# Gate and up products of a mixture-of-experts block with the weights stationary

**Trace summary.** The page is one execution under the profiler, slowest core; times in us unless marked ns, Lnnn a source line. Parts: engine busy times, 40 slices in busy tenths (PEclk is TensorE's granted clock), DMA queues, the critical chain, the costliest instruction groups (busy, mean ns, idle before and its releaser), DMA issues.

```text
span 1939.5 us, 29781 instructions; the slowest of 8 cores (1892.8 to 1939.5 us)
## 1 busy us (share of the span) xinstructions
PE 1702.7 (88%) x9802; PEld 840.6 (43%) x9802; DVE 571.0 (29%) x1335; ACT 488.9 (25%) x785; POOL 756.9 (39%) x736
## 2 busy tenths in 40 slices
PE   3566899998889799999998998989999898999997
PEld 1223455555444344444444443434444343444443
DVE  2333555555562133122222221212212121222221
ACT  1122666677452111111111111111111111111111
POOL 0000444444000003300356565656656565566650
PEclk8778999999999899999999999999999999999999
DMA  9320399202974813224689869797798959872211
GB/s 180 97 87 1 55 109 110 34 2 89 320 257 80 158 33 34 34 35 87 120 152 168 132 104 166 134 165 136 111 169 160 156 84 171 145 119 35 27 19 32
DMA packets 98313, 208.58 MB, mean 108 GB/s; under 512 B 70510, under 2 KB 70638, under 8 KB 89984
## 3 DMA queue, kind: packets, MB, share of 16 engines
q0 software_dynamic: 80896, 171.75, 53.9%
q1 hardware_dynamic: 17280, 34.93, 5.7%
HBM read 2024.89 MB, written 54.07 MB: 1072 GB/s over the span
## 4 chain that ended last, share of the span: by engine, by line
PE 54%; DMA 11%; issue 5%; DVE 2%; another core or an unknown queue 2%; ACT 2%; POOL 0%; POOLq 0%; DVEq 0%; ACTq 0%; SPq 0%
PE ps L692 17%; PE ps L671 16%; PE ps L696 14%; DMA W<-gu,ring 8%; PE ps L640 2%; DMA out<-yb 2%; PE ps L580 1%; PE ps L630 1%; DMA out<-x 1%; ACT hb L1100 1%; PE ps L541 1%; PE ps L447 1%; DVE hT L993 1%; PE ps L524 0%
## 5 line engine op out<-in xcount | busy, mean ns | idle before, releaser
L692 PE MATMUL ps<-W,xTb 128*128 (+1 forms) x1760 | 436.2, 393 | 49.3 <-issue 29.7
L1011 DVE TENSOR_TENSOR hb<-hb,ps 128x512 bf16<-128x512 bf16 x220 | 151.3, 688 | 1004.8 <-ACT hb L1100 532.0
L696 PE MATMUL ps<-W,xTb 128*128 (+1 forms) x1760 | 418.4, 380 | 0.2 <-issue 0.2
L671 PE MATMUL ps<-W,hT 128*128 (+1 forms) x1760 | 399.7, 380 | 3.1 <-DMA W<-dn,ring 2.5
L421 POOL DMA_INDIRECT W<-gu,ring x304 | 303.1, 997 | 224.1 <-PE ps L696 88.7
L1100 ACT ACTIVATE hb<-ps 128x512 bf16<-128x512 f32 x220 | 131.4, 597 | 744.1 <-PE ps L640 503.4
L692 PEld LDWEIGHTS ps<-W,xTb 128*128 128x128 bf16 x1760 | 172.3, 100 | 245.3 <-issue 78.3
L696 PEld LDWEIGHTS ps<-W,xTb 128*128 128x128 bf16 x1760 | 173.5, 99 | 213.5 <-issue 10.5
L671 PEld LDWEIGHTS ps<-W,hT 128*128 128x128 bf16 x1760 | 168.2, 98 | 185.9 <-issue 6.8
L431 POOL DMA_INDIRECT W<-dn,ring x152 | 151.3, 995 | 143.7 <-PE ps L671 113.6
L1063 ACT ACTIVATE pT<-ps,negm 128x512 bf16<-128x512 f32 (+1 forms) x288 | 183.3, 666 | 85.8 <-PE ps L524 52.3
(11 more groups left out here) (166 smaller groups left out, 1346.3 us busy)
## 6 DMA issues: line engine op xcount, KB each, us to landing
xt<-x SPq DMA_DIRECT2D x16, 512.0 KB, 5.1
xw<-x SPq DMA_DIRECT2D x16, 512.0 KB, 8.3
sgu<-gu POOLq DMA_DIRECT2D x2, 4096.0 KB, 62.5
W<-sgu POOLq DMA_DIRECT2D x4, 2048.0 KB, 22.0
out<-x SPq DMA_DIRECT2D x16, 512.0 KB, 9.9
out<-yb POOLq DMA_DIRECT2D x16, 512.0 KB
W<-gu POOLq DMA_DIRECT2D x4, 2048.0 KB, 39.0
W<-gu,ring POOLq DMA_INDIRECT x304
```

Source lines behind the costliest of these rows:

```text
L671: mm = e.matmul(ps[5 + half][:, :], hT[c % 3][:, q * 128:(q + 1) * 128], wslice(32768 + c * 4096 + q * 1024 + half * 512, 512), start=c == ...
L692: mm = e.matmul(ps[(c % 2) * 2][:, :], xT[:, kc * 128:(kc + 1) * 128], wslice(c * 8192 + kc * 1024, 512), start=kc == 0, stop=kc == 7)
L696: mm = e.matmul(ps[(c % 2) * 2 + 1][:, :], xT[:, kc * 128:(kc + 1) * 128], wslice(c * 8192 + kc * 1024 + 512, 512), start=kc == 0, stop=kc ...
L1011: e.tensor_mul(hb[:, :], hb[:, :], ps[(c % 2) * 2 + 1][:, :]).then_inc(s_h, 1)
```

**Starting point.**

| | value |
|---|---|
| median of three runs | 1941.7 us |
| profiled execution, its own time | 1941.3 us |
| its span, slowest core | 1939.5 us (cores 1892.8 to 1939.5) |
| TensorE matmul busy | 1702.7 us, 88%, 9802 matmuls |
| TensorE weight loads busy | 840.6 us, 43% |
| VectorE, ScalarE, GpSimd busy | 29%, 25%, 39% |
| mean granted clock, slowest core | 0.957 of full speed |

**Task.**

```python
def _L0_attn_ref(x, w_aq, w_ak, w_av, w_ao):      # 8 heads of 128
    q = _rope(einsum('btm,mhd->bthd', x, w_aq)); k = _rope(einsum('btm,mhd->bthd', x, w_ak))
    v = einsum('btm,mhd->bthd', x, w_av)
    s = einsum('bihd,bjhd->bhij', q, k) / 128     # causal mask, softmax
    return einsum('bihd,hdm->bim', einsum('bhij,bjhd->bihd', softmax(s), v), w_ao)

def _L0_ffn_ref(x, router_w, experts_bias, w1, w3, w2, sw1, sw3, sw2):
    D, H, E, K, S = (1024, 2048, 8, 2, 1)
    shared_out = (silu(xf @ sw1) * (xf @ sw3)) @ sw2
    logits = xf @ router_w.T + experts_bias
    rw, sel = top_k(logits, K); rw = softmax(rw)
    cw = (one_hot(sel, E) * rw[..., None]).sum(axis=1)
    moe_out = einsum('te,teh,ehd->td', cw, silu(xf @ w1) * (xf @ w3), w2)
    return moe_out + shared_out

x = x + _L0_attn_ref(_layernorm(x), ...)
x = x + _L0_ffn_ref(_layernorm(x), ...)
```

**Change tried.** Gate and up: each weight tile of 128 x 128 is the stationary operand and the 128 tokens of xT move, so the products come out transposed, and silu and the product with up write hT at once. The transposes of h, their copies and their two semaphores go; hT has four buffers.

```diff
-    hb = at("hb", WK + 6144, [128, 512], BF16)
-    hT = [at(f"hT{i}", WK + 7168 + 1024 * i, [128, 512], BF16) for i in range(3)]
+    hT = [at(f"hT{i}", WK + 6144 + 1024 * i, [128, 512], BF16) for i in range(4)]
...
-                for kc in range(KC):
-                    mm = e.matmul(ps[(c % 2) * 2][:, :], xT[:, kc * 128:(kc + 1) * 128],
-                                  wslice(c * 8192 + kc * 1024, 512), start=kc == 0, stop=kc == 7)
+                for q in range(4):
+                    for kc in range(KC):
+                        mm = e.matmul(ps[(c % 2) * 2][:, q * 128:(q + 1) * 128],
+                                      wslice(c * 8192 + kc * 1024 + q * 128, 128),
+                                      xT[:, kc * 128:(kc + 1) * 128],
+                                      start=q == 0 and kc == 0, stop=q == 3 and kc == 7)
                 mm.then_inc(s_g, 1)
...                                    (up: the same, + 512, into ps[(c % 2) * 2 + 1])
-                if c >= 1:
-                    h_transpose(i, c - 1)
...
             down(0)
-            h_transpose(i, 3)
             down(1)
...
-                if n:
-                    e.wait_ge(s_ht, n)
-                e.activation(hb[:, :], ps[(c % 2) * 2][:, :], AF.Silu).then_inc(s_si, 1)
+                if i:
+                    e.wait_ge(s_d, 4 * i - 3 + c)
+                e.activation(hT[c][:, :], ps[(c % 2) * 2][:, :], AF.Silu).then_inc(s_si, 1)
...
-                e.tensor_mul(hb[:, :], hb[:, :], ps[(c % 2) * 2 + 1][:, :]).then_inc(s_h, 1)
-                if c >= 1:
-                    ht_copy(i, c - 1)
+                e.tensor_mul(hT[c][:, :], hT[c][:, :], ps[(c % 2) * 2 + 1][:, :]).then_inc(s_h, 1)
+                if i == 0:
+                    top_two(c)
+                if i == 3:
+                    slots(c)
+                if i == 4 and c < 2:
+                    slots(4 + c)
+                if i == 6:
+                    plan(c)
+                if i == 7 and c < 2:
+                    plan(4 + c)
```

```diff
-    xn = [at(f"xn{i}", 98560 + 16384 + 2048 * i, [128, DM], BF16) for i in range(2)]
+    xn = [at(f"xn{i}", 98560 + 16384 + 2048 * i, [128, DM], BF16) for i in range(4)]
...
+        e.wait_ge(s_xn, 2)
         e.dma_start(out=wqs[:, :], in_=d_wq).then_inc(s_wq, 16)
+        e.wait_ge(s_xn, 4)
         e.dma_start(out=wks[:, :], in_=d_wk).then_inc(s_wk, 16)
...
         def ring_fill(b):
-            if b >= 2:
+            if b >= 3:
...
-                        e.wait_ge(s_gl[k][s], 16 * (b - 1))
+                        e.wait_ge(s_gl[k][s], 16 * (b - 2))
```

More of the change, by code:

```diff
@@ L183, in build_nc @@
     pen = at("pen", WK + 15552, [128, 40], F32)
-    ring = [at(f"ring{i}", WK + 15712 + 64 * i, [128, 16], U32) for i in range(2)]
+    ring = [at(f"ring{i}", WK + (15712, 15776, 16000)[i], [128, 16], U32) for i in range(3)]
     poff = at("poff", WK + 15840, [1, 40], I32)
@@ L258, in build_nc @@
     s_g, s_u, s_si, s_h = S("g_mm"), S("u_mm"), S("silu"), S("h")
-    s_ht, s_hT, s_d, s_y, s_ac = S("h_tr"), S("hT"), S("down_quarter"), S("y_evict"), S("acc")
+    s_d, s_y, s_ac = S("down_quarter"), S("y_evict"), S("acc")
     CONST_ID = cbf[:, 0:128]
@@ L288, in sync_program @@
             e.dma_start(out=xt[t % 4][:, :], in_=x_t[t]).then_inc(s_x[t % 4], 16)
-            if t == 3:
+            if t == 8:
                 e.dma_start(out=csn[:, :], in_=d_csn).then_inc(s_csn, 16)
@@ L423, in gpsimd_program @@
                             in_offset=bass.IndirectOffsetOnAxis(
-                                ap=ring[b % 2][:, s * 8 + GU_COL[k]:s * 8 + GU_COL[k] + 1], axis=0),
+                                ap=ring[b % 3][:, s * 8 + GU_COL[k]:s * 8 + GU_COL[k] + 1], axis=0),
                             bounds_check=NX * 512 - 1, oob_is_err=False).then_inc(s_gl[k][s], 16)
@@ L433, in gpsimd_program @@
                             in_offset=bass.IndirectOffsetOnAxis(
-                                ap=ring[b % 2][:, s * 8 + DN_COL[k]:s * 8 + DN_COL[k] + 1], axis=0),
+                                ap=ring[b % 3][:, s * 8 + DN_COL[k]:s * 8 + DN_COL[k] + 1], axis=0),
                             bounds_check=NX * 256 - 1, oob_is_err=False).then_inc(s_dl[k][s], 16)
@@ L478, in tensor_program @@
                     tr = e.transpose(psb[t % 2][:, kc * 128:(kc + 1) * 128],
-                                     xn[t % 2][:, kc * 128:(kc + 1) * 128], CONST_ID)
+                                     xn[t % 4][:, kc * 128:(kc + 1) * 128], CONST_ID)
                 tr.then_inc(s_tr, 1)
@@ L632, in x_block @@
             tr.then_inc(s_xt, 1)
-        def h_transpose(i, c):
-            n = 4 * i + c
-            e.wait_ge(s_h, n + 1)
-            if n:
[L638 to L642, removed]
         x_block(0)
@@ L665, in down @@
                         e.wait_ge(s_dl[c // 2][1], 16 * (b + 1))
-                e.wait_ge(s_hT, 4 * i + c + 1)
+                e.wait_ge(s_h, 4 * i + c + 1)
                 if c == 0 and i:
@@ L670, in down @@
                     for half in range(2):
-                        mm = e.matmul(ps[5 + half][:, :], hT[c % 3][:, q * 128:(q + 1) * 128],
+                        mm = e.matmul(ps[5 + half][:, :], hT[c][:, q * 128:(q + 1) * 128],
                                       wslice(32768 + c * 4096 + q * 1024 + half * 512, 512),
@@ L690, in tensor_program @@
                     e.wait_ge(s_x2, 2 * NTT)
-                for kc in range(KC):
-                    mm = e.matmul(ps[(c % 2) * 2][:, :], xT[:, kc * 128:(kc + 1) * 128],
-                                  wslice(c * 8192 + kc * 1024, 512), start=kc == 0, stop=kc == 7)
-                mm.then_inc(s_g, 1)
-                for kc in range(KC):
-                    mm = e.matmul(ps[(c % 2) * 2 + 1][:, :], xT[:, kc * 128:(kc + 1) * 128],
-                                  wslice(c * 8192 + kc * 1024 + 512, 512), start=kc == 0, stop=kc == 7)
+                for q in range(4):
[4 more added lines that the diff above has]
+                                      start=q == 0 and kc == 0, stop=q == 3 and kc == 7)
+                mm.then_inc(s_g, 1)
+                for q in range(4):
+                    for kc in range(KC):
+                        mm = e.matmul(ps[(c % 2) * 2 + 1][:, q * 128:(q + 1) * 128],
+                                      wslice(c * 8192 + kc * 1024 + 512 + q * 128, 128),
+                                      xT[:, kc * 128:(kc + 1) * 128],
+                                      start=q == 0 and kc == 0, stop=q == 3 and kc == 7)
                 mm.then_inc(s_u, 1)
-                if c >= 1:
-                    h_transpose(i, c - 1)
             if i + 1 < NBLK:
@@ L774, in o_evict @@
                   ps[4][:, 0:258].rearrange("p (i d) -> p i d", d=129)]
-            for a in range(2):
-                own(e.reciprocal(rl[a][:, 0:2].rearrange("p (i d) -> p i d", d=1),
-                                 o2[a][:, :, 128:129]))
+            e.reciprocal(rl[0][:, 0:2].rearrange("p (i d) -> p i d", d=1), o2[0][:, :, 128:129])
+            own(e.reciprocal(rl[1][:, 0:2].rearrange("p (i d) -> p i d", d=1), o2[1][:, :, 128:129]))
             if j >= 2:
@@ L791, in ot_copy @@
                           psb[7][:, 0:512]).then_inc(s_rc, 1)
-        for t in range(NTT + 3):
+        for t in range(NTT + 4):
             if t < NTT:
@@ L800, in vector_program @@
                 v = t - 2
+                e.wait_ge(s_tr, v + 1)
+                e.tensor_copy(xnT[:, :].rearrange("p (c m) -> p c m", m=T)[:, :, v * 128:(v + 1) * 128],
+                              psb[v % 2][:, :].rearrange("p (c m) -> p c m", m=128)).then_inc(s_xnT, 1)
+            if t < NTT:
+                norm_coeffs(0, t)
+            if 3 <= t <= NTT + 2:
+                v = t - 3
                 e.wait_ge(s_v, 2 * v + 2)
@@ L804, in vector_program @@
                               ).then_inc(s_vd, 1)
[L805 to L814, removed]
-            if t >= 6 and (t - 6) % 4 == 0:
-                norm_max((t - 6) // 2)
-                norm_max((t - 6) // 2 + 1)
+            if t >= 6 and (t - 6) % 4 == 0:
+                rope_mul((t - 6) // 2)
+                rope_mul((t - 6) // 2 + 1)
+            if t >= 7 and (t - 7) % 4 == 0:
+                norm_max((t - 7) // 2)
+                norm_max((t - 7) // 2 + 1)
         for n in range(NS + 5):
@@ L872, in vector_program, with top_two @@
         x_tile(0)
[L873 to L886, removed]
+        def top_two(part):
+            if part == 0:
+                own(e.reduce_max(one(m1a), by8(lg), axis=AX.X))
+                own(e.tensor_tensor(by8(km1), by8(lg), wide(m1a), ALU.is_equal))
+                own(e.tensor_mul(by8(ra), by8(km1), row8(e8)))
+                own(e.reduce_max(one(idv), by8(ra), axis=AX.X))
+            elif part == 1:
+                own(e.tensor_tensor(by8(km1), by8(ra), wide(idv), ALU.is_equal))
+                own(e.tensor_scalar_mul(ra[:, :], km1[:, :], -3e38))
```

(110 more changed lines are left out.)

**Outcome.** The edit cost 28.9% of the run time.

The kernel went from 1946.05 us to 2506.33 us (medians of five runs each): ratio 1.289, 95% interval 1.277 to 1.300.

What follows compares the result with a forecast made beforehand. TensorE was taken to set the time from the block stage on. 1942 - 30 (shared blocks) + 540 (routed blocks) - 15 (first norm, routing) + 30 (clock, instructions) = 2467 us; predicted 2465 us, 8 times in 10 between 2260 and 2650.

Steps and rivals of the forecast that it cites:

- The pace of routed products: 39 routed blocks: 0.12 us per gate or up product behind its register operation, 38.4 us a block, +13.8 us each, +540 us.
- The pace of 128-column products at constant addresses: 16 shared blocks: each gate or up product costs what a transpose costs, 0.057 us, so 256 take 14.6 us.
- Shared blocks: With the transposes of h gone, each gains perhaps 2 us of its 23, about 30 us over 16 blocks.
- First norm and spread routing: These parts of the change act once each and together save 15 us.
- Lower clock and more instructions: A half-busy TensorE may get the lower clock, hurting down products; with more instructions to fetch, 30 us added.
- The strongest way out: Register operations run beside matmuls, routed blocks gain like shared ones, about 1850 us; faster by over 2% was given 0.10.

**Why the prediction was right, and where a step missed.**

**The main cause.** The kernel got 29% slower because each gate and up product of the 39 routed blocks has a register operation of TensorE's sequencer ahead of it. Such a product needs an address of its own, a register plus a constant, and with that sum ahead of each, weight load and matmul come only every 0.133 us. A product with 512 moving columns lasts 0.215 us and hides this; one with 128 columns lasts 0.056 us and doesn't. On core 3 the 38 routed blocks between equal points went from 24.75 to 39.57 us each, +563 us of +561 us in all; the other parts nearly cancel.

How far this is shown: with the addresses made constants, so that the operations went and all products stayed, cores 4 to 7 fell from 2464 to 1854 us. With the weights still at constants and one register operation per product put back on the other operand, they rose to 2445 us. With a register in the same operand's address but eight operations in a block, they took 1860 us. In the kernel before, with its 512-column products, taking the operations out changed nothing: 1903 against 1906 us. It is neither the orientation alone nor the register in the address, but an operation ahead of every narrow product. With constants alone and with eight operations there is one execution each; the 2445 us came out as 2448 us in a second one. How the 0.077 us beyond 0.056 us divide between the operation, listed with 46 ns, and the rest is not shown.

Step by step:

- **The pace of routed products.** The forecast took 0.12 us for operation, load and matmul from two bursts that the sequencer had made while running ahead, and 38.4 us for a block. The mechanism was right. Measured: 0.133 us and 39.6 us; the pace was 10% low and the block 3%, as the first of its eight groups of 32 products took only 2.38 us, with part of its operations done during the down products. The increase by block was put at 13.8 us and was 14.8 us, for 39 blocks 580 us where the forecast had 540.
- **The pace of 128-column products at constant addresses.** Read off the transposes as 0.057 us, measured as 1.79 us / 32 = 0.056 us. The Trainium skill, "TensorE: Matmul & The Clock Gate", section "Wait — 56ns, not 53.3ns?", has 55 to 56 ns for this, and the trace agrees. Its section "Back-to-back issue gap" gives about 81 ns for a stream of load and matmul pairs with 128 columns, and about 131 ns with 512; here such pairs, without a register operation, ran at 56 ns, and with 512 columns at 215 ns, and the measurement decides.
- **Shared blocks: the step that missed.** "With the transposes gone a shared block gains perhaps 2 us of its 23, about 30 us over 16 blocks." An undisturbed shared block gained 0.41 us (22.06 to 21.65 us): 256 products of 0.056 us are 14.3 us where 64 of 0.215 us were 13.8 us, which gives back half of the transposes' 0.9 us; and the 23 us were a routed block's. The forecast's own terms gave less than 2 us too: 14.6 - 13.8 us lost on the products, 0.9 us of transposes and some 0.8 us of their waits (45 us over 55 blocks) gained, 0.9 us in all. On core 3 the 16 blocks together lost 22.5 us. In four of them, while GpSimd issued small indirect DMAs, idle gaps of 21 us in all appeared inside the groups and the granted clock fell to 0.50 behind them, so that these four went from 98.7 to 124.0 us. With the old orientation and all else changed they took 98.1 us, so the gaps come with the 128-column products. Core 6 had no such gaps and gained 4.3 us over the 16 blocks. What makes the gaps is open.
- **First norm and spread routing: mis-sized.** Put at 15 us; the first block began 41 us earlier, and with these parts alone cores 4 to 7 were 37 us faster. The page before had the wait for the first normed tiles as 78 us of TensorE's time, and after it is 19 us, with another 36 us taken over by the copies of the transposes; the granted clock of the first 195 us rose from 0.82 to 0.90. The stall in the fourth shared block, which the spreading might have taken, stayed (13.8 us before, 14.7 us after). TensorE waits there for VectorE's product with up, which waits for silu, and ScalarE stands 25 to 28 us at the eviction of yb until the write of yb has landed: it is not the routing that makes it.
- **Lower clock and more instructions: 30 us added.** In the routed blocks, where the forecast feared for the down products, the granted clock did not fall: it stood at 1.00, the 2.4 GHz level, while a 128-column product began every 0.133 us; the core's mean rose from 0.957 to 0.977. It was lower than before in the four shared blocks with gaps, 0.83 to 0.89 over each, where it had been 0.93 to 1.00. That twice the instructions cost time by being fetched is shown by no run. The windows of core 3 after (us, busy of PE, PEld, DVE, ACT and POOL, clock, share of DMA, GB/s):

```profile
600.00:1000.00 400.00, 362.03 (x4352) 288.36 (x4350) 64.72 (x141) 50.96 (x88) 75.91 (x79) 0.93 0.43 70
1000.00:1400.00 400.00, 398.21 (x3000) 274.69 (x2999) 37.48 (x70) 37.22 (x61) 147.17 (x141) 1.00 0.50 93
```

- **The sum.** 2465 us against 2506 us, inside 2260 to 2650. On core 3 the measured minus the forecast terms are +40 us for the routed blocks, +52 for the shared ones, -26 for the first norm and the routing and -30 for clock and instructions, 36 us in all. That it is only 36 is luck in part; the large term carried it.
- **The strongest way out**, that the operation would run beside the matmuls and the time would be 1850 us, did not happen. Even without any operation the slowest core took 1963 us, as cores 0 to 3 then stood idle for 82 to 105 us by the waits named issue, most of it in gaps inside the groups. On cores 4 to 7 the new orientation without operations is worth some 14 us (1868 with the old one, 1854 with the new, one execution). The transposes were cheap, 0.41 us of an undisturbed block net of the narrower products, and in the routed blocks even that doesn't show, because they wait for their weights: 24.15 us a block on core 6 in the kernel before, 24.14 us with the new orientation at constant addresses, and 21.65 us when the loads move no weights.

**What to carry to other kernels.**

Before cutting a wide matmul into narrow ones, count what the sequencer does for each, not only the columns: with a register operation ahead of it a product of 128 columns cost 0.133 us in place of 0.056 us. By an estimate from these times it wants some 300 columns or more to hide that (0.133 us at the 0.42 ns that 512 columns in 0.215 us give each), or its sums have to be worked out once and used many times. The latter was shown with eight addresses of the moving operand; for the 256 different weight tiles of a block it was not tried. Bursts of the sequencer's operations while the engine is still busy show this price in the profile before the change is made (0.12 to 0.13 us here). And a matmul row at 94% says nothing of pace; take the distance from start to start.

**What the runs showed that was not expected.**

- A register in the moving operand's address is free for a 128-column product (0.056 us with it and without it); only working out a new sum costs, 0.133 - 0.056 = 0.077 us, though the operation itself is listed with 46 ns.
- At 0.056 us per product some cores show gaps of 0.3 to 1 us inside groups of 32, in clusters, with 82 to 105 us of waits named issue in all on cores 0 to 3, and next to none on others with the same program. They stayed when the weight loads moved no bytes. In the changed kernel, at 0.133 us per product, they are nearly gone in routed blocks (0.4 us after 940 us on core 3). The slower pace alone doesn't keep them away: with one register operation per product on the moving operand and the same pace, cores 0 and 1 had 46 and 76 us of them there (granted clock 0.96 and 0.95), cores 2 and 3 0.5 us. The Trainium skill, "Runtime: NRT & Kernel Launch", section "Instruction fetch mechanics", says that fetching is hidden by the sequencer's own pace of issue. No run here shows whether fetching makes the gaps.
- Waits for weights can hide a gain. On core 6 a routed block was on average 2.1 us longer than an undisturbed one in the kernel before (24.15 and 22.06 us), and 2.5 us longer with the new orientation at constant addresses (24.14 and 21.65 us).
